# A four-layer sandwich kernel on one core: planner durations, phase tables, the third weight split and the joined shifts

## The edit

**Durations.** Some assumed durations of the planner are raised: `x_stats` 0.9 to 1.15, `h_stats` 0.85 to 1.3, `h_rstd` 1.0 to 1.15, `h_norm` 0.28 to 0.6, `cos_in` 0.28 to 0.4, `sin_in`, `cos_out` and `h_bias` 0.45 to 0.6, `sin_out` 0.28 to 0.6, `lora_x` 0.9 to 1.5, `p_low` and `p_high` 0.9 to 1.4, `turns` 1.5 to 2.2, `q_shift` 0.7 or 1.0 to 0.78 or 1.4, `q_scale` 0.85 to 1.0 with a lag of 1.0. This changes no instruction, only the order on every engine.

**Tables.** `p_sq` now comes after chunk A's `full` of block 1, `turns` of layer l after that of block 3 + l, `scales` after that of block 8. **Third split.** The second and third weight splits both stand in step t = 3 of the loop over tiles, before the first rotation; the third stood in step 4. **Joined shifts.** A tile of the down weight is shifted by two instructions of 128x512 where four of 128x128 did both shifts: a left shift with a table broadcast along the row (`tensor_tensor`), then an arithmetic shift right by 28.

```diff
-                put("DVE", 0.9, "x_stats", s, tau, after=(("x_sum", s, tau),), rank=rank)
+                put("DVE", 1.15, "x_stats", s, tau, after=(("x_sum", s, tau),), rank=rank)
...
-        put("DVE", 0.9, "p_sq", after=(("chan_in",), ("wo", THEN_WO[-1])), rank=3)
+        put("DVE", 0.9, "p_sq", after=(("chan_in",), ("full", 1, 0, 1)), rank=3)
...
-                put("DVE", 1.5, "turns", l, k, after=(("p_high", 3), ("side_lo", 2), ("wo", THEN_WO[-1]), ("turns", l, k - 1)), rank=3)
+                put("DVE", 2.2, "turns", l, k, after=(("p_high", 3), ("side_lo", 2), ("wo", THEN_WO[-1]), ("turns", l, k - 1), ("full", 1, 0, 3 + l)), rank=3)
...
-        put("DVE", 1.0, "scales", after=(("side_lo", 2), ("p_sq",)), rank=3)
+        put("DVE", 1.0, "scales", after=(("side_lo", 2), ("p_sq",), ("full", 1, 0, 8)), rank=3)
...
-                if 2 <= t <= 4:
-
-                    dve.wait_ge(sem("w_split_hi"), t - 1)
-                    nc.vector.tensor_tensor(w_lo[:, t - 2, :, :], RAW[t - 2], w_hi[:, t - 2, :, :].bitcast(F32), ALU.subtract).then_inc(sem("w_split"), 1)
+                for j in {2: (0,), 3: (1, 2)}.get(t, ()):
+                    dve.wait_ge(sem("w_split_hi"), j + 1)
+                    nc.vector.tensor_tensor(w_lo[:, j, :, :], RAW[j], w_hi[:, j, :, :].bitcast(F32), ALU.subtract).then_inc(sem("w_split"), 1)
...
-                        for k in range(4):
-                            w = stage_w[0:n, q % 2, k * P:(k + 1) * P].bitcast(I32)
-                            ins = nc.vector.tensor_scalar(w, w, shifts[0:n, k, 0:1], shifts[0:n, k, 1:2], ALU.logical_shift_left, ALU.arith_shift_right)
+                        w = stage_w[0:n, q % 2, :].bitcast(I32)
+                        by_block = w.rearrange("p (k h) -> p k h", k=KD)
+                        link(nc.vector.tensor_tensor(by_block, by_block, shifts[0:n, 0:KD, 0:1].to_broadcast([n, KD, P]), ALU.logical_shift_left))
+                        ins = nc.vector.tensor_scalar(w, w, shifts[0:n, 0, 1:2], None, ALU.arith_shift_right)
...
-        sh[:, e, 0] = np.where(low, 28, 0)
-        sh[:, e, 1] = np.where(low, 28, 4)
+        sh[:, e, 0] = np.where(low, 28, 0 if e == 4 else 24)
+        sh[:, e, 1] = np.where(low, 28, 4 if e == 4 else 28)
```

More of the change, by code:

```diff
@@ L344, in norm @@
             source = (("h_zero", ch, k) if n == 0 else ("h_conv", ch, n - 1, k) if n % 2 else ("h_mlp", ch, n - 1, k))
-            put("DVE", 0.85, "h_stats", ch, n, k, after=(source,), rank=0)
-            put("POOL", 1.0, "h_rstd", ch, n, k, after=(("h_stats", ch, n, k),), rank=0)
+            put("DVE", 1.3, "h_stats", ch, n, k, after=(source,), rank=0)
+            put("POOL", 1.15, "h_rstd", ch, n, k, after=(("h_stats", ch, n, k),), rank=0)
             put("DVE", 0.28, "h_centre", ch, n, k, after=(("h_stats", ch, n, k),), rank=0)
-            put("DVE", 0.28, "h_norm", ch, n, k, after=(("h_rstd", ch, n, k), ("h_centre", ch, n, k)), rank=0)
+            put("DVE", 0.6, "h_norm", ch, n, k, after=(("h_rstd", ch, n, k), ("h_centre", ch, n, k)), rank=0)
             put("PE", 0.3, "h_turn", ch, n, k, after=(("h_norm", ch, n, k),), rank=0)
@@ L358, in mixer @@
                     put("ACT", 0.4, "active", ch, n, k, after=(("h_turn", ch, n, k),), rank=0)
-                    put("DVE", 0.28, "cos_in", ch, n, k, after=(("active", ch, n, k), ("turns", l, 1)), rank=0)
-                    put("POOL", 0.45, "sin_in", ch, n, k, after=(("active", ch, n, k), ("turns", l, 1)), rank=0)
+                    put("DVE", 0.4, "cos_in", ch, n, k, after=(("active", ch, n, k), ("turns", l, 1)), rank=0)
+                    put("POOL", 0.6, "sin_in", ch, n, k, after=(("active", ch, n, k), ("turns", l, 1)), rank=0)
                     before = [("cos_scan", ch, n, 0), ("sin_scan", ch, n, 0), ("carry", n - 2)] if k else [("carry", n)] if ch else [("decay",)]
@@ L363, in mixer @@
                     put("DVE", 0.45, "sin_scan", ch, n, k, after=(("sin_in", ch, n, k), ("cos_scan", ch, n, k)), rank=0)
-                    put("POOL", 0.45, "cos_out", ch, n, k, after=(("cos_scan", ch, n, k),), rank=0)
-                    put("DVE", 0.28, "sin_out", ch, n, k, after=(("sin_scan", ch, n, k),), rank=0)
+                    put("POOL", 0.6, "cos_out", ch, n, k, after=(("cos_scan", ch, n, k),), rank=0)
+                    put("DVE", 0.6, "sin_out", ch, n, k, after=(("sin_scan", ch, n, k),), rank=0)
                     put("PE", 0.55, "h_back", ch, n, k, after=(("cos_out", ch, n, k), ("sin_out", ch, n, k), ("scales",)), rank=0)
@@ L371, in mixer @@
                     norm(ch, n + 1, k)
-                    put("POOL", 0.45, "h_bias", ch, n + 1, k, after=(("h_conv", ch, n, k),))
+                    put("POOL", 0.6, "h_bias", ch, n + 1, k, after=(("h_conv", ch, n, k),))
                     put("DVE", 0.3, "affine", ch, n + 1, k, after=(("h_turn", ch, n + 1, k),), rank=0)
@@ L466, in lora_tokens @@
             put("ACT", 0.65, "lora_xh", ch, after=(("lora_xa", ch),) + ((("gate_up", 1, 0, NM - 1, 1, 2),) if ch else ()), rank=0)
-            put("DVE", 0.9, "lora_x", ch, after=(("lora_xh", ch),), rank=0)
+            put("DVE", 1.5, "lora_x", ch, after=(("lora_xh", ch),), rank=0)
         def ffn(s, ch):
```

6 lines of the change are left out of this document (3 added, 3 removed).

## What the kernel has to compute

```python
x = x + _layernorm(_L0_attn_ref(_layernorm(x, axis=-1), ...), axis=-1)
x = x + _layernorm(_L0_ffn_ref(_layernorm(x, axis=-1), ...), axis=-1)
x = x + _layernorm(_L1_attn_ref(_layernorm(x, axis=-1), ...), axis=-1)
x = x + _layernorm(_L1_ffn_ref(_layernorm(x, axis=-1), ...), axis=-1)
```

## Baseline

| | us |
|---|---|
| median of 3 runs (858.61, 858.93, 854.3) | 858.61 |
| the profiled execution, its own time | 855.57 |
| its span in the profile | 853.8 |
| busy PE, DVE, POOL, ACT | 757.6, 559.9, 444.7, 341.1 |
| mean granted clock of PE, as a share of full speed | 0.973 |

### Its profile

One profiled execution on the slowest core, in us unless ns is written; L12 is line 12 of the kernel. 1 busy time (PEld: TensorE's weight loads), 2 busy tenths in 40 slices (PEclk: granted clock), 3 DMA queues, 4 the chain that ended last, 5 costly groups with the idle time before them and its releaser, 6 DMA issues. The chain is left out here.

```text
span 853.8 us, 12935 instructions
## 1 busy us (share of the span) xinstructions
PE 757.6 (89%) x4483; PEld 549.6 (64%) x4483; DVE 559.9 (66%) x1211; ACT 341.1 (40%) x575; POOL 444.7 (52%) x595
## 2 busy tenths in 40 slices
PE   3799899999988976778999898889989989999995
PEld 2588655555555555557776676666767766688883
DVE  4444567777767368997447887888788787480015
ACT  5021156656666453323323433423344342433510
POOL 4333223454344234454747855855787584666732
PEclk9899889999999998989999999999999999999998
DMA  9002656554470021354674433542543121233301
GB/s 307 4 0 48 199 174 223 174 171 152 153 264 2 1 95 32 103 159 151 216 243 129 139 130 93 157 141 86 171 131 103 45 78 26 75 116 118 91 1 50
DMA packets 56945, 101.38 MB, mean 119 GB/s; under 512 B 13616, under 2 KB 17200, under 8 KB 54704
## 3 DMA queue, kind: packets, MB, share of 16 engines
q1 hardware_dynamic: 53616, 82.21, 31.2%
q0 software_dynamic: 2304, 16.78, 5.4%
q10 hardware_dynamic: 960, 1.57, 0.7%
HBM read 74.58 MB, written 27.00 MB: 119 GB/s over the span
## 5 line engine op out<-in xcount | busy, mean ns | idle before, releaser
L1509 PE MATMUL psum<-xt_hi,wgu_hi 128*128 128x512 f32 (+1 forms) x352 | 142.3, 404 | 0.0
L1509 PE MATMUL psum<-xt_hi,wgu_lo 128*128 128x512 f32 (+1 forms) x352 | 141.2, 401 | 0.0
L1509 PE MATMUL psum<-xt_lo,wgu_hi 128*128 128x512 f32 (+1 forms) x352 | 140.5, 399 | 0.0
L1299 DVE TENSOR_REDUCE negmax<-psum 128x2 f32<-128x1024 f32 (+3 forms) x128 | 104.3, 823 | 37.4 <-PE psum L1415 36.2
L783 POOL TENSOR_TENSOR wgu_lo<-raw,wgu_hi 128x512 fp32r<-128x512 f32 (+1 forms) x88 | 116.5, 1328 | 23.3 <-ACT wgu_hi L922 22.5
L820 POOL TENSOR_SCALAR_AFFINE_SELECT probs<-probs 128x256 f32<-128x256 f32 x128 | 52.4, 409 | 119.3 <-ACT probs L979 118.8
L979 ACT ACTIVATE probs<-psum 128x1024 f32<-128x1024 f32 (+3 forms) x128 | 89.5, 709 | 49.2 <-PE psum L1612 47.1
L783 POOL TENSOR_TENSOR wd_lo<-raw,wd_hi 128x512 fp32r<-128x512 f32 (+1 forms) x44 | 58.0, 1326 | 51.7 <-ACT wd_hi L929 51.7
L1143 DVE TENSOR_TENSOR hf<-sg,psum 128x512 f32<-128x512 f32 (+1 forms) x44 | 30.0, 681 | 77.6 <-PE psum L1509 55.5
L922 ACT ACTIVATE wgu_hi<-raw 128x512 fp32r<-128x512 f32 (+1 forms) x88 | 54.1, 617 | 61.3 <-PE psum L1506 41.0
L1509 PEld LDWEIGHTS psum<-xt_hi,wgu_lo 128*128 128x128 f32 (+1 forms) x352 | 66.0, 187 | 16.1
(11 more groups left out here) (208 smaller groups left out, 1574.1 us busy)
## 6 DMA issues: line engine op xcount, KB each, us to landing
raw<-full SPq DMA_DIRECT2D x60, 256.0 KB, 2.7
raw<-in_gu_t SPq DMA_DIRECT2D x40, 256.0 KB, 2.9
stage_w<-in_w SPq DMA_DIRECT2D x30, 256.0 KB, 3.0
full<-stage_w SPq DMA_DIRECT2D x30, 256.0 KB, 2.0
xt_hi<-turned POOLq DMA_DIRECT2D x7, 1024.0 KB, 5.2
xt_lo<-turned POOLq DMA_DIRECT2D x7, 1024.0 KB, 7.4
turned<-w_hi SPq DMA_DIRECT2D x52, 128.0 KB, 3.1
turned<-w_lo SPq DMA_DIRECT2D x26, 128.0 KB, 2.4
```

The costliest lines, as they stand in the source:

```text
L1299: nc.vector.tensor_reduce(negmax[:, g, i, :], pair_of_banks(e)[:, :, 0:(i + 1) * P], AX_X, ALU.max, negate=True).then_inc(sem("row_max"), 1)
L1509: ins = nc.tensor.matmul(bank[q % 3][0:n, :], (wgu_hi, wgu_lo)[hi_w][:, q % 4, k, 0:n], XT[hi_x][:, k, ch * 512:ch * 512 + 512], start=ite ...
```

## Measured

Change in run time: -2.3%.

The changed kernel takes 837.17 us (median of 4 runs, 834.6 to 840.07), the kernel before 858.32 over its 4: a ratio of 0.977, 95% interval 0.973 to 0.980, so 21 us. The forecast was 829, range 810 to 847. The direction and the range held; 8 of the 30 us between 858.6 and 829 did not come.

A forecast was written before the change was run, and what follows sets the result against it. PE, busy 89% of the span, was taken to set the time, so only its idle time could be won. Terms -7.2 - 2.5 - 9.5 - 9 + 0.5 = -27.7 us, from 855.6 profiled (median 858.6): forecast 829, range 810 to 847.

The forecast's parts named there:

- Third split: In the projection: split placed ahead of the first rotation removes PE's 5.2 us stall and slow-clock matmuls behind it, -7.2 us.
- Joined shifts: Down-weight tiles: 5 us less DVE work over eleven tiles, hidden behind PE, so 0 counted, bounds -1 to +1 us.
- LoRA start: Start of the LoRA tokens: PE's 2.86 us wait for a split of x shrinks, -2.5 us, bounds 0 to -3.5.
- Chunk A: Chunk A of the first feed-forward: tables no longer delay merges, leaving 6 of 15.4 us of waits, -9.5 us.
- the rival of stretched tables: Chunk A: POOL splits hold the table instructions, so it gains nothing or loses; 838 to 847 us, chance 0.15.
- First mixer stage: First mixer: main matmuls fill gaps between norms, norms 95.5 us, tail 30, stage 145; -9 us, bounds -13 to +1.
- Second mixer stage: Second mixer: norms 94 us, tail 27.5 with a PE wait of some 5; +0.5 us, bounds -6 to +7.
- Waits wholly gone: Rival: second mixer's chain covers itself, chunk A keeps only 2 us of waits, first mixer gains more; under 816, chance 0.12.
- The slower one: Rival: both mixers keep 34.1 and 28.0 us of other time while tails are exposed; over 860 us, chance 0.05.
- The order does little: Rival: queue orders differ but the same waits come last, only the split's gain counts; 847 to 852 us, chance 0.06.

## Looking back

### Why the prediction was right, and where it was off

**Third split, right.** Forecast -7.2. The stretch it aimed at became 7.3 us shorter, by the stall and its slow matmuls as said. The experiment on it alone gave 7.4, with an interval of some 6 to 9; that this agrees to 0.2 is in part luck, since on the mean of the profiles only 5.7 of it is left at the first output product (see the last section), and the forecast counted no loss in attention.

**LoRA start, right.** Forecast -2.5; from the first output product to the LoRA tokens 23.2 us became 21.2, -2.0, in every kernel with the new `x_stats` (21.4 in one).

**Chunk A, mechanism right, too large.** Forecast -9.5; -6.0. The waits for `merge` over all of chunk A fell from 12.8 us (11.5 in the shorter window of the earlier trace rows) to 7.0, where I had said 2; before and after:

```profile
PE psum L1489 <- DVE raw L1135: 12.8, 5, 7.3
...
PE psum L1489 <- DVE raw L1134: 7.0, 5, 3.7
```

The failed step is that the later merges wait "each by a step", "some 2 at the mean of 0.31". The instructions on `turn_tmp` were not dearer than before, 15.6 us for 16.9 in the earlier trace rows, so the rival of stretched tables falls too (by the time alone it would not: 837.2 is 0.8 us below its range):

```profile
336.00:430.00 94.00, 15.62 (x54) 0.98 0.55 178
```

But those 15.6 are not spread evenly: the order puts four doubling steps and a packed tile between the fourth `merge` and the fifth, and PE's longest wait, 3.7 us, is for that one. (The upper bound of this term also has a slip: with 1.29 us for each second instruction a stretched step is 4.4 us, not 4.0, so +20 for +17. Nothing hangs on it.)

**First mixer stage, right in the middle and short in the tail.** Norms forecast 95.5, measured 91.9; tail forecast 30, measured 35.2. Sum -7.1 for -9. The failed step was "the chain there is 27 us long, so it is just covered". I took that length from the earlier trace rows, from the old order. In the new one the last `xt_lo` comes 34.5 us behind the turn, and 33.1 to 34.5 in the four profiles whose queues are the same up to there. Of the 7.7 us more, 6.3 are there long before `offsets`: the last norm comes in two halves, and the turn of the second now follows that of the first by 11.2 us, where it was 5.0. That half is ready at 566.60, but its turn stands in PE's queue behind 21 main and LoRA matmuls in a row:

```profile
566.31 0.29 DVE L1244 TENSOR_TENSOR hn<-hn,inv_dev 128x128 f32<-128x128 f32 x1
...
569.95 0.27 PE L1535 MATMUL psum<-ident,hn 128*128 128x128 f32 x1
```

So matmuls put into a chain's gaps can also hold up the chain, which the prediction did not count. How much sooner the last `xt_lo` would come without that is not shown: with `x_stats` at 1.05 the two turns are 7.1 us apart, and it still comes at 32.8, in another order. Part of the excess is the slow matmuls behind PE's wait for `y`: a granted clock of 0.90 in this tail, 0.95 in the other three of those profiles, whose tails are 33.9 to 34.8.

**Second mixer stage.** Forecast +0.5; +2.7. Norms 92.9 for 94, and idle time in the tail came as announced (5.4 of 30.6 us, forecast 5), though in several waits. The tail is 30.6 for 27.5. What the sum lacked is the clock. Two stretches of the changed kernel, the second tail and the start of the last feed-forward, columns as in the earlier trace rows:

```profile
717.00:735.00 18.00, 14.33 (x40) 8.79 (x39) 13.29 (x28) 4.54 (x8) 7.41 (x15) 0.72 0.14 39
735.00:739.00 4.00, 4.00 (x12) 3.09 (x12) 3.75 (x10) 0.00 (x0) 2.29 (x5) 0.57 0.46 156
```

Behind PE's waits there the matmuls run at the lower of the two levels (1.2 and 2.4 GHz) for a while; 0.63 us in the rows of L1529 above is such a matmul, 0.40 one at full clock. I had counted this for the third split and not for a wait that the change creates. It makes the last feed-forward 1.3 us longer, which the prediction had as full and out of reach, and it is part of the 6.7 us by which PE is busier with the same matmuls.

This price is not the same each time. The kernel without the joined shifts has the changed kernel's 4483 matmuls in the same order; its second tail and its last feed-forward:

```profile
702.63:730.17 27.54, 20.79 (x84) 12.20 (x83) 23.08 (x53) 9.57 (x15) 18.54 (x33) 0.98 0.20 63
730.17:825.35 95.18, 94.99 (x396) 75.31 (x396) 20.70 (x41) 30.11 (x52) 49.88 (x46) 0.97 0.23 65
```

There the tail took the 27.5 us of the forecast, with PE idle for 6.8 of them and the clock at 0.98, and the slow matmuls came behind its last wait, in the feed-forward, 2.4 us longer than before the change. Tail and feed-forward together took 124.7 and 122.7 us in the two executions, where the forecast has 120.3: a term for the clock was missing, and its size and place differ between two executions of the same order.

**Joined shifts, right.** Counted 0, measured 0.

**What the parts did not tell.** By the experiments the parts alone give 7.4 (split), some 3 (ties), 0 (durations), 0 (joined): 10 to 11, and together 21. The prediction summed stages of one finished order, read from that order, and so did not need the parts to be independent. A sum over the edits would have come out at half.

**The rivals.** Waits wholly gone: gone beside the norms, not in the tails. The slower one: the tails did get exposed, but the norms did not keep their 34.1 and 28.0 us beside the main matmuls; 21 and 22 are left (91.9 and 92.9 less 304 x 0.233). The order does little: wrong by 11 us.

### What to carry to other kernels

Where a greedy list sets all queues, read the finished order stage by stage and cost that; "truer" durations are not a gain in themselves, and here one of them between its old and its new value beat both kernels. A wait of PE can cost, besides its length, slow matmuls behind it, so a chain at a stage's end is better covered by work kept for it; holding 24 matmuls back for that did not pay here by itself. A step that a wait points at, as `offsets` here, is not thereby what sets the stage's length: moving it brought no gain that is clear of the spread between profiles of the same queues, and the new list lost 7 us elsewhere.
